# Rows of the expert blocks turned ahead of the products, and the hidden rows of blocks 18 to 36 turned by DMA

### Which function is being tuned?

```python
x = x + ffn0(cond0(x, itokA, ...), ...)   # ffn0: layernorm, top-2 of 8 experts
x = x + ffn1(cond1(x, itokC, ...), ...)   # cond1: adapter of one of 10 languages; ffn1: quantized
# x: (8, 256, 256) f32, 2048 tokens. The middle of ffn0:
for eid in range(8):
    xe = xf * dense_gate[:, eid:eid + 1]
    gu = xe @ gate_up_w[eid].T            # 256 -> 2 x 512
    gate, up = jnp.split(gu, 2, axis=-1)
    hidden = jax.nn.silu(gate) * up
    out = out + hidden @ down_w[eid].T    # 512 -> 256
```

### Which lines change?

Blocks 18 to 36 (before: 24 to 36) have their hidden rows transposed by DMA. In every block TensorE transposes the next block's rows before its own gate and up products (before: behind them), and `split_x` moves ahead of silu and of `hm`; the transposed rows now have three buffers. GpSimd's program is untouched. SyncE issues five adapters ahead of the lists (before: four), then eight list entries, and lays the other entries, the residual rows and the other adapters between the transposing transfers.

```diff
@@ -991,10 +991,10 @@
         orow = [mix[:, (UNR + u) * D:(UNR + u + 1) * D] for u in range(UNR)]
         sg = gelu_g[:, :, :].rearrange("p c s -> p (c s)")
         hm = hid[:, :, :].rearrange("p c s -> p (c s)")
-        xgT = mix[:, 2 * UNR * D:2 * UNR * D + KD * P].bitcast(F16).rearrange("p (h k s) -> p h k s", h=2, k=KD)
+        SHOWN_BLOCKS = -(-PHASES[1][1] // UNR) * UNR
         hT_near = hid_hl[:, 0].rearrange("p h c s -> p h (c s)").rearrange("p h (k s) -> p h k s", k=KE)
         pX, pH = pG[1], pL[1]
-        TURNED = range(NBLK - UNR * 5, NBLK - 2)
+        TURNED = range(SHOWN_BLOCKS, NBLK - 2)
         up_banks = [pL[0], halves[1][:, 1, :], pR]
         turned_in = [sem(f"turned_in{u}") for u in range(UNR)]
         X_LOOP = TURNED.start // UNR
@@ -1032,6 +1032,10 @@
         RB = 4
         rr = adapt[:, base:base + RB * TOPK * TB * D].rearrange("p (q r t d) -> p q r t d", q=RB, r=TOPK, t=TB)
         h_at = [adapt[:, base + n * KE * P:base + (n + 1) * KE * P].bitcast(F16) for n in range(2 * UNR)]
+        later = base + 2 * UNR * KE * P
+        xgT = [at.bitcast(F16).rearrange("p (h k s) -> p h k s", h=2, k=KD) for at in
+               [mix[:, 2 * UNR * D:2 * UNR * D + KD * P]] + [adapt[:, later + n * KD * P:later + (n + 1) * KD * P]
+                                                             for n in range(UNR - 1)]]
         base += RB * TOPK * TB * D
         x2T = adapt[:, base:base + KD * S].rearrange("p (k s) -> p k s", k=KD)
         base += KD * S
@@ -1183,9 +1187,9 @@
             pool.wait_ge(one_row, 1)
 
         def moe_act(act):
-            def split_x(j):
+            def split_x(j, u):
                 act.wait_ge(xt_done, j + 1)
-                nc.scalar.activation(xgT[:, 0], pX[:, 0:D].rearrange("p (k s) -> p k s", k=KD), ACT.Copy,
+                nc.scalar.activation(xgT[u][:, 0], pX[:, 0:D].rearrange("p (k s) -> p k s", k=KD), ACT.Copy,
                                      scale=SN).then_inc(xh_done, 1)
 
             def emit(j):
@@ -1196,11 +1200,11 @@
                                      scale=1.0 / (SHE * SE)).then_inc(out_ready, 1)
 
             def block(j, u, last=False):
+                if not last:
+                    split_x(j + 1, (u + 1) % UNR)
                 act.wait_ge(gu_done, 2 * j + 1)
                 nc.scalar.activation(sg, pG[0][:, :], ACT.Silu,
                                      scale=tab[:, bass.ds(j * 4, 1)]).then_inc(silu_done, 1)
-                if not last:
-                    split_x(j + 1)
                 if isinstance(j, int) and 0 < j < SHOWN:
                     emit(j - 1)
                 if isinstance(j, int) and j == 2:
@@ -1217,7 +1221,7 @@
                     nc.scalar.activation(hT_near[:, 0], pH[:, :].rearrange("p (k s) -> p k s", k=KE),
                                          ACT.Copy).then_inc(hth_done, 1)
             cond_act(act)
-            split_x(0)
+            split_x(0, 0)
             act.wait_ge(y_done, NB - 1)
             move_out(act, E_out, NB * NP)
             nc.scalar.activation(tiny[:, 52:53], ones[:, 0:1], ACT.Silu)
@@ -1262,19 +1266,28 @@
                     sp.dma_start(aGam[:, at, :], cgammaT[one, :, :].rearrange("l p k -> p l k")).then_inc(adapt_in, 16)
                     sp.dma_start(aBet[:, at, :], cbetaT[one, :, :].rearrange("l p k -> p l k")).then_inc(adapt_in, 16)
             sp.wait_ge(dn_done, NB * NP)
-            with sp.Fori(0, NB // 2) as b:
+            SOON = 5
+            with sp.Fori(0, SOON) as b:
                 adapter(b)
-            load_table(sp, 2)
-            sp.wait_ge(res_stored, 16 * NB)
-            for b in range(NB):
-                t = slice(b * TB, (b + 1) * TB)
-                sp.dma_start(X[:, t, :], res_dram.rearrange("(n p) d -> p n d", p=P)[:, t]).then_inc(ffn1_in, 16)
+            first_list = PHASES[2][0]
+            sp.wait_ge(table_ready, 3)
+            sp.wait_ge(routed, 16 * TOPK * TB * NB)
+            lists = list(range(first_list, NBLK))
+            for j in lists[:8]:
+                load_entry(sp, j // UNR, j % UNR)
             for n, j in enumerate(TURNED):
                 u = j % UNR
                 sp.wait_ge(htl_done, j + 1)
                 sp.dma_start_transpose(h_turned[u].rearrange("p h k s -> p (h k) s"), h_at[u]).then_inc(turned_in[u], 16)
-                if n < NB:
-                    adapter(NB // 2 + n // 2, n % 2)
+                for m in lists[8 + 2 * n:10 + 2 * n]:
+                    load_entry(sp, m // UNR, m % UNR)
+                if n in (7, 8):
+                    sp.wait_ge(res_stored, 16 * NB)
+                    for b in range((n - 7) * NB // 2, (n - 6) * NB // 2):
+                        t = slice(b * TB, (b + 1) * TB)
+                        sp.dma_start(X[:, t, :], res_dram.rearrange("(n p) d -> p n d", p=P)[:, t]).then_inc(ffn1_in, 16)
+                if 9 <= n < 9 + 2 * (NB - SOON):
+                    adapter(SOON + (n - 9) // 2, (n - 9) % 2)
             sp.wait_ge(adapt_in, 6 * 16 * NB)
             sp.wait_ge(ffn1_in, FFN1_LOADS)
             for u in range(UNR):
@@ -1283,10 +1296,10 @@
                 load_rows(sp, b)
 
         def moe_dve(dve):
-            def split_x(j):
+            def split_x(j, u):
                 dve.wait_ge(xh_done, j + 1)
-                nc.vector.scalar_tensor_tensor(xgT[:, 1], pX[:, 0:D].rearrange("p (k s) -> p k s", k=KD), SN,
-                                               xgT[:, 0], ALU.mult, ALU.subtract).then_inc(xl_done, 1)
+                nc.vector.scalar_tensor_tensor(xgT[u][:, 1], pX[:, 0:D].rearrange("p (k s) -> p k s", k=KD), SN,
+                                               xgT[u][:, 0], ALU.mult, ALU.subtract).then_inc(xl_done, 1)
 
             def emit(i, u):
 
@@ -1320,7 +1333,7 @@
                     nc.vector.tensor_tensor(hT_near[:, 1], pH[:, :].rearrange("p (k s) -> p k s", k=KE), hT_near[:, 0],
                                             ALU.subtract).then_inc(htl_done, 1)
             held = dve.alloc_register("held_dve")
-            tl, rl = cond_dve(dve, held, lambda: split_x(0))
+            tl, rl = cond_dve(dve, held, lambda: split_x(0, 0))
             g = NB - 1
             route_dve(dve, "probs", 2, rl)
             route_dve(dve, "first", 2, rl)
@@ -1431,9 +1444,9 @@
                     for k in range(KD):
                         wh = GUh[:, k, bass.ds(e, 1), h * FE:(h + 1) * FE].rearrange("p e f -> p (e f)")
                         wl = GUl[:, k, bass.ds(e, 1), h * FE:(h + 1) * FE].rearrange("p e f -> p (e f)")
-                        nc.tensor.matmul(bank[:, :], xgT[:, 0, k, :], wh, start=(k == 0), stop=False)
-                        nc.tensor.matmul(bank[:, :], xgT[:, 1, k, :], wh, start=False, stop=False)
-                        last = nc.tensor.matmul(bank[:, :], xgT[:, 0, k, :], wl, start=False, stop=(k == KD - 1))
+                        nc.tensor.matmul(bank[:, :], xgT[u][:, 0, k, :], wh, start=(k == 0), stop=False)
+                        nc.tensor.matmul(bank[:, :], xgT[u][:, 1, k, :], wh, start=False, stop=False)
+                        last = nc.tensor.matmul(bank[:, :], xgT[u][:, 0, k, :], wl, start=False, stop=(k == KD - 1))
                     last.then_inc(gu_done, 1)
 
             def transpose_h(j):
@@ -1464,6 +1477,8 @@
 
             def block(i, u, first=False, last=False, between=()):
                 j = i * UNR + u
+                if not last:
+                    transpose_x(i + 1 if u == UNR - 1 else i, (u + 1) % UNR)
                 gate_up(i, u)
                 for step, b in between:
                     gate_pe(pe, held, step, b)
@@ -1471,10 +1486,8 @@
 
                 def next_expert():
                     pe.reg_load(expert[(u + 1) % UNR], be_i[0:1, bass.ds(j + 1, 1)])
-                if not last:
-                    if not late:
-                        next_expert()
-                    transpose_x(i + 1 if u == UNR - 1 else i, (u + 1) % UNR)
+                if not last and not late:
+                    next_expert()
                 back = out_of(j)
                 if not first and back:
                     down(i if u >= back else i - 1, (u - back) % UNR)
```

### What did one profiled run look like?

The page is one execution under the profiler, slowest core; times in us unless marked ns, Lnnn a source line. Parts: engine busy times, 40 slices in busy tenths (PEclk is TensorE's granted clock), DMA queues, the critical chain, the costliest instruction groups (busy, mean ns, idle before and its releaser), DMA issues.

```text
span 572.6 us, 12291 instructions
## 1 busy us (share of the span) xinstructions
PE 533.1 (93%) x4030; PEld 397.6 (69%) x4031; DVE 422.9 (74%) x831; ACT 305.4 (53%) x470; POOL 226.5 (40%) x280
## 2 busy tenths in 40 slices
PE   7899999999999999998989999999999998988992
PEld 4788888889888888886856666666555554653371
DVE  2978988797889888898878567345456663889892
ACT  4866664655656556654553344443443323688581
POOL 2000130503315562155667867735455541840023
PEclk9999999999999999998999999999999999999978
DMA  7995336345462664526131382326366544500003
GB/s 255 314 337 193 118 100 224 138 149 178 152 223 74 186 203 133 180 75 213 39 102 32 90 252 50 85 59 203 85 117 140 119 76 147 174 2 1 1 19 128
DMA packets 72271, 76.82 MB, mean 134 GB/s; under 512 B 29400, under 2 KB 62556, under 8 KB 72220
## 3 DMA queue, kind: packets, MB, share of 16 engines
q1 hardware_dynamic: 67452, 65.83, 37.5%
q0 software_dynamic: 4768, 10.30, 6.0%
HBM read 60.94 MB, written 11.76 MB: 127 GB/s over the span
## 4 chain that ended last, share of the span: by engine, by line
PE 48%; DVE 17%; issue 11%; POOL 9%; DMA 7%; ACT 6%; SPq 1%; POOLq 0%; ACTq 0%; DVEq 0%
PE psum_half L1434 5%; PE psum_half L1435 4%; PE psum_half L1436 4%; DVE ffn_area L821 3%; PE psum_half L919 3%; PE psum_half L921 3%; PE psum_half L920 3%; POOL placed_rows L499 3%; PE psum_half L1460 3%; PE psum_half L1462 2%; PE psum_half L1461 2%; DVE moe_area L821 2%; DVE hid L803 2%; DMA ffn_area<-xn_rows,book 2%; DVE hid_hl L811 2%
## 5 line engine op out<-in xcount | busy, mean ns | idle before, releaser
L919 PE MATMUL psum_half<-xt_area,ffn_area 128*128 128x256 f16 x512 | 139.6, 273 | 1.9 <-DVE ffn_area L788 1.4
L921 PE MATMUL psum_half<-xt_area,ffn_area 128*128 128x256 f16 x512 | 139.6, 273 | 0.0
L920 PE MATMUL psum_half<-xt_area,ffn_area 128*128 128x256 f16 x512 | 139.5, 273 | 0.0
L602 ACT ACTIVATE gelu_g<-psum_half 128x512 f32<-128x512 f32 x64 | 37.9, 593 | 72.0 <-PE psum_half L921 71.9
L942 PE MATMUL psum_half<-ffn_area,hid_hl 128*128 128x256 f16 x256 | 70.3, 275 | 5.7 <-ACT E_out L565 5.7
L945 PE MATMUL psum_half<-ffn_area,hid_hl 128*128 128x256 f16 x256 | 70.4, 275 | 0.0
L944 PE MATMUL psum_half<-ffn_area,hid_hl 128*128 128x256 f16 x256 | 70.4, 275 | 0.0
L821 DVE SCALAR_TENSOR_TENSOR ffn_area<-stage,ffn_area 128x1024 f16<-128x1024 f32 x46 | 60.9, 1338 | 3.1 <-ACT ffn_area L615 2.3
L1434 PE MATMUL psum_half<-moe_area,ffn_area 128*128 x156 | 59.2, 380 | 2.8 <-issue 1.7
L1305 DVE SCALAR_TENSOR_TENSOR hid<-psum_half,book,gelu_g 128x512 f32<-128x512 f32 x39 | 29.2, 749 | 43.3 <-PE psum_half L1436 41.2
L803 DVE SCALAR_TENSOR_TENSOR hid<-psum_half,gelu_g 128x512 f32<-128x512 f32 x64 | 44.1, 689 | 20.7 <-ACT gelu_g L602 18.7
(11 more groups left out here) (265 smaller groups left out, 1156.4 us busy)
## 6 DMA issues: line engine op xcount, KB each, us to landing
stage<-in_Wi SPq DMA_DIRECT2D x16, 1024.0 KB, 5.2
stage<-in_guT SPq DMA_DIRECT2D x8, 1024.0 KB, 6.0
stage<-in_Wo SPq DMA_DIRECT2D x7, 1024.0 KB, 6.2
ffn_area<-moe_rows SPq DMA_DIRECT2D x16, 256.0 KB, 4.5
xt_area<-in_dnT SPq DMA_DIRECT2D x6, 512.0 KB, 7.1
xb_sb<-in_x SPq DMA_DIRECT2D x8, 256.0 KB, 2.9
residual_rows<-xb_sb SPq DMA_DIRECT2D x8, 256.0 KB, 7.2
xn_rows<-XN SPq DMA_DIRECT2D x8, 256.0 KB
```

Source lines behind the costliest of these rows:

```text
L919: nc.tensor.matmul(o, wh[:, k, f], XTh[:, k, tok], start=(k == 0), stop=False)
L920: nc.tensor.matmul(o, wh[:, k, f], XTl[:, k, tok], start=False, stop=False)
L921: last = nc.tensor.matmul(o, wl[:, k, f], XTh[:, k, tok], start=False, stop=(k == KD - 1))
```

### What were the times without the change?

| | |
|---|---|
| median of 3 runs | 576.48 us (576.09 to 577.41) |
| profiled execution, its span | 574.41 us, 572.6 us |
| TensorE busy | 533.1 us (93%) |
| VectorE busy | 422.9 us (74%) |
| ScalarE busy | 305.4 us (53%) |
| GpSimd busy | 226.5 us (40%) |
| granted TensorE clock, mean | 0.986 of full speed |
| GpSimd in the chain that ended last | 9% of the span |
| DMA in that chain | 7% of the span |

### Did it help?

The edit cost 3.6% of the run time.

The changed kernel takes 595.02 us (median of 3 runs, 594.04 to 602.64) against 576.48 us; the ratio of after to before is 1.0364, 95% interval [1.0287, 1.0441]. It is slower by 18.5 us.

What follows compares the result with a forecast made beforehand. The prediction took a two-block loop through GpSimd's gathers to bound the kernel from block 22's rows to block 38's: 89.7 us against 71.2, 18.4 lost, 1.8 given back, about 16.7, settled at 15.5; forecast 592 us, range 583 to 600.

Steps and rivals of the forecast that it cites:

- The loop and its place: Block 22's rows to block 38's: the two-block loop from transpose to gather grows from 8.63 to 11.2 us and binds.
- The way to a faster kernel, gathers that land in time: Same sixteen steps: TensorE keeps 4.11 us a block, 65.8 instead of 71.2, kernel about 569 us; chance of faster 0.06.
- The slots of list entries, residual rows and adapters: Between SyncE's transfers: slots of residual rows and adapters should not bind at the slower pace; no size given.
- the length of a round: Two blocks in the loop: 8.63 + 2.58 = 11.2 us, eight rounds 89.7 against 71.2 before, 18.4 lost.
- gathers that land earlier: In the eight rounds: less traffic beside a gather may save some tenths each, a few us in all.
- the settled 15.5 us of loss: Whole kernel: about 16.7 us lost by the sum, settled at 15.5 after allowing for earlier gathers; slower had chance 0.92.
- the four that the sum counted: Ahead of the eight rounds: four hidden transposes fewer on TensorE give back 1.8 us.

### Why was the prediction right, and where its sum was off?

**The main cause is the order of GpSimd's list against the transposes moved ahead.** In blocks whose down product comes two blocks late, the gather of rows stands behind a scatter, the scatter waits for a down product, and with the rows turned ahead of the gate and up products this down product can't start before those products are done. With only the gathers put ahead of the scatters, and all else of the change left in, the kernel took 574.58 us, ratio to before 0.9954 [0.9912, 0.9996], where the change as made stands at 1.0364 [1.0287, 1.0441]; TensorE's waits for gathered rows fell from 20.1 to 0.7 us.

**The loop and its place: right.** The forecast was that a loop of row transpose, gate and up, down, move out, scatter and gather, 8.6 us for two blocks before, would hold 2.6 us of products more and set the pace from block 22's rows to block 38's. The trace after shows just that chain, and TensorE's waits begin at block 23's rows. With the transposes ahead but only blocks 24 to 36 turned, the kernel took 588.84 us; with the blocks turned but the transposes behind, 575.96, the same as before (576.57).

**The way to a faster kernel, gathers that land in time: it did not happen as the change was made.** The forecast named about 569 us for it. With the gathers put ahead of the scatters they do land in time, and the median is 574.58, the lowest run 570.34: not the full gain. From block 22's rows to block 38's its trace has 71.4 us where the forecast had 65.8. SyncE takes up to 4.57 us there for a transfer and two list entries where TensorE needs 4.12 for a block, and a gather beside the residual rows took 5.2 us; how the 5.6 us divide among these and other waits was not worked out. Four of its ten executions also ran at a lower granted clock (0.975 or 0.976, 577.19 to 578.88 us).

**The slots of list entries, residual rows and adapters: they set no pace, but one round was longer beside the residual rows.** They were said not to bind at the slower pace. Two kernels with the new list and without the loop, one with the gathers put ahead of the scatters (574.58 us), one with the transposes put back behind the products (575.96), were not slower than before. But gathers beside the residual rows took some 2 us longer than the median one, as told below.

**The term that was mis-sized is the length of a round.** The sum had 11.2 us for two blocks, 89.7 in all, and took off a few us for gathers that land earlier; measured were 93.3 us in eight rounds, 11.7 each. So the sum of the rounds was 3.6 us short, and the settled 15.5 us of loss came out as 18.5. Its base was one round of the kernel before, 8.63 us from block 34's rows to block 36's; the next one, to block 38's, took 464.03 - 454.76 = 9.27, and all eight before took 8.9 on average. The gathers did land earlier at the median (3.1 us after their issue, against 3.63 in the base round), but the average round was no shorter for it. The rounds differ, by the starts of the transposes: 13.2, 11.2, 12.8, 10.9, 10.8, 10.6, 12.2, 11.7 us. Beside the three longest the trace shows:

- In the round from block 26's rows to 28's SyncE sent the residual rows (at 418.40 us and, near its end, at 424.31), and the gather that ended the round took about 5 us. So did the next one, which ended the interleaved round from block 27's rows to 29's (430.36 - 417.42 = 12.9 us). The median gather of the stretch lands 3.1 us after its issue, the shortest 2.7.
- In the rounds from block 22's and block 34's rows TensorE's granted clock fell for a few us, right behind a wait (last section).

The Trainium skill's page "DMA: Bandwidth & Descriptors" (section on the anatomy of one DMA on the GpSimd path) gives a DMA issued from GpSimd a fixed cost of about 2.0 us, most of it the confirmation of the write, and 1 us more per 436 KB. For 128 KB of rows that is an estimate of 2.3 us. The trace has 2.7 at the least and 3.1 as the median, so a gather here costs some tenths more than by the Trainium skill's fit, and up to 5.0 us beside other traffic.

The record of a gather on GpSimd lasts only 1.0 us. The Trainium skill's page "Perfetto Trace Analysis" (section on the profiler window per engine type) says that for a software DMA the recorded end is that of descriptor generation and that the movement is hidden; the trace agrees, as the rows were transposed only 2.8 us and more after a gather's start (414.59 to 417.42).

**A smaller term was left out:** the step at which the down product goes from one block late to two has no down product in it. With the change this step lies in block 19, ahead of the sixteen steps, and takes 383.13 - 380.32 = 2.8 us instead of 4.1; before, it lay in block 25, inside them, and took 4.1 all the same, as TensorE waited 1.1 us for the split of the rows. And by block 22's rows three blocks had lost their hidden transposes, not the four that the sum counted. From block 19's rows to block 22's the kernel before took 392.78 - 379.12 = 13.7 us, the kernel after 387.25 - 376.21 = 11.0: 2.6 us given back (1.3 for the three, 1.3 for the step) where the sum had 1.8. The longer rounds cost 93.3 - 71.2 = 22.1 us; less 2.6 that is 19.5, nearly all of the 19.7 by which the span grew.

### What carries over to other kernels?

Before work is moved ahead of other work on the busy engine, follow what it waits for around the loop: here the input of the moved transpose came from a queue entry that stood behind the output of a block two steps back, and what was put between the transpose and that output (2.6 us of products) was paid about once in two blocks (rounds of 11.7 us instead of 8.9). A queue that works in order needs its loads ahead of those stores that wait for late results; when a consumer moves earlier, the list of its producer has to move with it. Two changes that are each safe or small alone can lengthen the stretch in which such a loop binds: turning six blocks more by DMA made no measurable difference alone, moving the transposes ahead lost 12.3 us alone, and both together lost 18.5.

### What was not expected of the hardware?

Waits of 2 to 3 us were at times followed by a fall of TensorE's clock. The windows of the kernel after (from:to, length, busy time of each engine with its instructions, granted clock, DMA share, GB/s), around the wait of 2.96 us ahead of block 23's rows:

```profile
390.00:394.40 4.40, 1.53 (x14) 1.07 (x11) 1.77 (x3) 0.63 (x1) 2.38 (x4) 1.00 0.52 122
394.40:398.00 3.60, 3.51 (x12) 1.47 (x13) 0.42 (x1) 1.07 (x2) 1.20 (x2) 0.70 0.66 142
398.00:400.40 2.40, 2.40 (x15) 1.59 (x14) 0.75 (x1) 0.24 (x1) 0.00 (x0) 0.74 0.08 9
400.40:404.50 4.10, 4.10 (x28) 2.46 (x26) 2.11 (x4) 1.57 (x4) 1.86 (x3) 1.00 0.50 36
```

And the timeline of TensorE there:

```profile
395.04 0.38 PE L1448 MATMUL psum_half<-moe_area,ffn_area 128*128 x1
395.25 0.38 PE L1449 MATMUL psum_half<-moe_area,ffn_area 128*128 x1
...
396.80 0.63 PE L1448 MATMUL psum_half<-moe_area,ffn_area 128*128 x1
397.22 0.63 PE L1449 MATMUL psum_half<-moe_area,ffn_area 128*128 x1
```

The products first start 0.21 us apart, and from about 395.9 us 0.43 us apart: the lower of the two levels, 1.2 instead of 2.4 GHz. Twelve products and the transpose took 4.4 us instead of the 2.8 of the next block. The Trainium skill's page "TensorE: Matmul & The Clock Gate" (section on the 56 ns gap) gives 215.7 ns from start to start at the higher level and 426.7 at the lower for such products of 512 columns; the trace agrees. The same happened behind a wait of 1.93 us ahead of block 35's rows, at 464 us, but not behind the waits of 2.58 us at 424 and of 2.69 us at 476. In the kernel with the transposes ahead but only blocks 24 to 36 turned, the clock fell behind waits of 2.97 and 2.26 us (0.57 right behind the first and 0.71 behind the second; the steps to the next transpose took 5.93 and 5.89 us) and not behind waits of 2.31 and 2.79 (1.00; 4.25 and 4.60 us). So the length of the wait alone does not tell which one is followed by a fall; what does is open. A fall costs about 1.7 us beyond its wait, some 3.5 us over the two in the kernel after, which is about the part of the rounds that the sum lacked. That the falls alone make up the difference wasn't tried.
